# A fused graph-network kernel: adjacency chunks 2 to 27 loaded in pairs, 2048 columns of a row in one piece

**Profile.** One profiled execution on the slowest core, in us unless ns is written; L12 is line 12 of the kernel. 1 busy time (PEld: TensorE's weight loads), 2 busy tenths in 40 slices (PEclk: granted clock), 3 DMA queues, 4 the chain that ended last, 5 costly groups with the idle time before them and its releaser, 6 DMA issues. The chain is left out here.

```text
span 1558.1 us, 19404 instructions
## 1 busy us (share of the span) xinstructions
PE 1422.6 (91%) x6934; PEld 670.4 (43%) x6934; DVE 1092.0 (70%) x2432; ACT 978.1 (63%) x1534; POOL 116.1 (7%) x154
## 2 busy tenths in 40 slices
PE   0867697989999999999999987999999999999996
PEld 0433243444444444444444433444444444444443
DVE  3677667877877868768778657576667676666663
ACT  1333526457457556456456559787888788788873
POOL 2111011100110100100100021000000000000000
PEclk9999799999999999999999997999999999999998
DMA  9999999993979979967969311000000000100100
GB/s 133 138 126 116 126 110 119 128 114 49 117 96 99 106 69 123 83 68 96 84 67 119 28 62 47 8 28 28 28 28 28 28 28 28 55 28 28 35 1 15
DMA packets 87684, 109.60 MB, mean 70 GB/s; under 512 B 4960, under 2 KB 71072, under 8 KB 87584
## 3 DMA queue, kind: packets, MB, share of 16 engines
q0 software_dynamic: 67584, 67.12, 47.1%
q1 hardware_dynamic: 20000, 41.20, 8.0%
HBM read 296.49 MB, written 13.14 MB: 199 GB/s over the span
## 5 line engine op out<-in xcount | busy, mean ns | idle before, releaser
L1222 PE MATMUL ps<-pos_masks,tables 128*128 128x512 fp8e4 x2048 | 616.4, 383 | 39.2 <-DVE pos_masks L607 32.1
L1004 ACT ACTIVATE neg_masks<-e_row,cols 128x512 int8<-128x512 f32 x816 | 509.7, 708 | 110.9 <-PE ps L1222 46.3
L1222 PE MATMUL ps<-neg_masks,tables 128*128 128x512 fp8e4 x1632 | 492.1, 383 | 0.0
L1180 PE MATMUL ps<-edge_masks,tables 128*128 128x512 fp8e4 (+1 forms) x2048 | 464.1, 385 | 0.0
L1222 PEld LDWEIGHTS ps<-pos_masks,tables 128*128 128x128 f16 x2048 | 200.4, 99 | 285.9 <-issue 49.5
L1180 PEld LDWEIGHTS ps<-edge_masks,tables 128*128 128x128 f16 x2048 | 201.4, 99 | 233.3 <-issue 13.7
L1222 PEld LDWEIGHTS ps<-neg_masks,tables 128*128 128x128 f16 x1632 | 161.3, 99 | 197.7 <-issue 9.0
L605 DVE TENSOR_TENSOR neg_masks<-pos_masks,neg_masks 128x2048 uint16<-128x2048 uint16 x102 | 125.0, 1225 | 91.4 <-ACT neg_masks L1004 88.3
L589 DVE TENSOR_SCALAR edge_masks<-edges 128x512 uint16<-128x512 uint16 x512 | 123.4, 306 | 78.1 <-PE ps L1180 78.1
L589 DVE TENSOR_SCALAR pos_masks<-edges 128x512 uint16<-128x512 uint16 x512 | 114.2, 285 | 88.4 <-PE ps L1222 88.4
L992 ACT ACTIVATE edges<-ps 128x1024 uint8<-128x1024 bf16 x64 | 65.1, 1017 | 172.5 <-PE ps L1189 172.5
(11 more groups left out here) (133 smaller groups left out, 845.0 us busy)
## 6 DMA issues: line engine op xcount, KB each, us to landing
adj_in<-adj POOLq DMA_DIRECT2D x84, 512.0 KB, 12.2
tables<-adj POOLq DMA_DIRECT2D x28, 512.0 KB, 31.2
e_row<-e_scratch SPq DMA_DIRECT2D x34, 256.0 KB, 3.9
edges<-adj POOLq DMA_DIRECT2D x16, 512.0 KB, 11.9
part_scratch<-a_c_rows SPq DMA_DIRECT2D x18, 256.0 KB, 2.5
part_in<-part_scratch SPq DMA_DIRECT2D x18, 256.0 KB, 3.0
edges<-x SPq DMA_DIRECT2D x8, 512.0 KB, 6.6
x_rows<-x SPq DMA_DIRECT2D x8, 512.0 KB, 5.5
```

Of the source, the lines that this page charges most:

```text
L1004: ins = e.activation(gate_bufs[GATE[m]][:, n:n + GR].bitcast(I8), e1row[:, q % 2, :], ACT.Sign, bias=t2[:, JC * c + j:JC * c + j + 1])
L1180: ins = e.matmul(ps[:, h, :], v_hl[:, i, JC * c + j, :], U0[:, n:n + GR].bitcast(kind), start=c == 0 and j == 0 and i == 0, stop=c == NCH ...
L1222: ins = e.matmul(z_bank(q, k), tab[:, c, 2 * k + i, j, :], mask[:, n:n + GR].bitcast(F8A), start=first and j == 0 and i == 0, stop=final a ...
```

**Old kernel.**

| what | value |
|---|---|
| time, median of 3 runs | 1558.68 us (1557.68 to 1558.89) |
| the profiled execution's own time | 1559.72 us |
| its span in the trace | 1558.1 us |
| PE (TensorE) busy | 1422.6 us, 91% |
| DVE (VectorE) busy | 1092.0 us, 70% |
| ACT (ScalarE) busy | 978.1 us, 63% |
| DMA queue of GpSimd (adjacency) | 67584 packets, 67.12 MB, 47.1% of 16 engines |

**Computes.**

```python
def L0(V, adj, w1, w2, w3, bias):
    o1 = (adj == 1).astype(f32) @ (V @ w1)
    o2 = (adj == 2).astype(f32) @ (V @ w2)
    o3 = (adj == 3).astype(f32) @ (V @ w3)
    return o1 + o2 + o3 + bias

def L1(X, adj, W, b, we1, be1, we2, be2):
    h = X @ W.T + b
    e = (h @ we1 + be1) + (h @ we2 + be2).T
    e = where(e >= 0, e, 0.01 * e)
    attention = softmax(where(adj > 0, e, -9e15), axis=1)
    return attention @ h

x = layernorm(x + L0(x, adj, ...))    # x is 8192 x 128, float32
x = layernorm(x + L1(x, adj, ...))    # adj is 8192 x 8192, int32, values 0 and 1
```

**Patch.** Chunks 2 to 27 are loaded as 13 pairs. A DMA of a pair moves 2048 columns of a row in one piece (8 KB in memory, 2 KB on the chip), 512 rows of the stripe to a DMA as before. The memory of the four buffers is now two buffers of a pair each. Both halves of a pair's load are issued once the second chunk of the pair that held the buffer has been packed. Chunks 0 and 1 are still loaded each by itself, and from chunk 28 on nothing changes but the moment at which chunk 28 is asked for (after chunk 25, before after chunk 24). VectorE's operands in check_and_pack become strided for chunks below 28: four runs of 1024 bytes, 2048 bytes apart.

```diff
--- before.py
+++ after.py
@@ -93,13 +93,31 @@
 ADDS = [q for q in range(NQ) if PRIOR[q] is not None]
 
 
-HOME = [k % 4 if k < 28 else (0, 1, 4)[(k - 28) % 3] if k < 54 else k % 2 for k in range(K)]
-
-LAST = [max([p for p in range(k) if HOME[p] == HOME[k]], default=None) for k in range(K)]
-FILL = [HOME[:k + 1].count(HOME[k]) for k in range(K)]
-
-ASK = [max(-1 if p is None else p for p in LAST[:k + 1]) for k in range(K)]
-GUEST = {n: max(k for k in range(K) if HOME[k] == n) for n in (2, 3, 4)}
+
+TWIN = 28
+UNITS = [(0,), (1,)] + [(k, k + 1) for k in range(2, TWIN, 2)] + [(k,) for k in range(TWIN, K)]
+HOME = [2 * (k // 2 % 2) if k < TWIN else (0, 1, 4)[(k - TWIN) % 3] if k < 54 else k % 2 for k in range(K)]
+
+
+def held(n):
+
+    k = UNITS[n][0]
+    if 2 <= k < TWIN:
+        return k - 3 if k >= 4 else None
+    if k < TWIN + 2:
+        return TWIN - 3 if k >= TWIN else None
+    return max([p for p in range(TWIN, k) if HOME[p] == HOME[k]], default=None)
+
+
+LAST = [held(n) for n in range(len(UNITS))]
+
+ASK = [max(-1 if p is None else p for p in LAST[:n + 1]) for n in range(len(UNITS))]
+SIGNAL = [1 if k == 1 else HOME[k] for k in range(K)]
+FILL = [0] * K
+for n, unit in enumerate(UNITS):
+    for k in unit:
+        FILL[k] = 2 * sum(SIGNAL[u[0]] == SIGNAL[k] for u in UNITS[:n + 1])
+GUEST = {2: TWIN - 1, 3: TWIN - 1, 4: max(k for k in range(K) if HOME[k] == 4)}
 AFTER = 9
 AGAIN = (K, K + 1, K + 2)
 
@@ -237,16 +255,24 @@
         y_high, y_low = ps[:, 4, :], ps[:, 5, :]
         y_high_t, y_low_t = [y.rearrange("p (t c) -> p t c", t=GT) for y in (y_high, y_low)]
 
-        homes = [in_raw[:, 0:8192], in_raw[:, 8192:16384],
-                 tab_raw[:, 2 * 4 * JC * D:3 * 4 * JC * D].bitcast(U8),
-                 tab_raw[:, 3 * 4 * JC * D:4 * 4 * JC * D].bitcast(U8),
-                 E_raw[:, (NS - 1) * JB * P:]]
+        twins = [in_raw, tab_raw[:, 2 * 4 * JC * D:4 * 4 * JC * D].bitcast(U8)]
+        homes = {0: in_raw[:, 0:8192], 1: in_raw[:, 8192:16384], 4: E_raw[:, (NS - 1) * JB * P:]}
 
         gate_bufs = [GN[:, 0:4096], GN[:, 4096:8192],
                      yT[:, :, :].rearrange("p h i -> p (h i)").bitcast(U8)]
 
+        def half_of(unit, h):
+
+            k = unit[0]
+            if k < TWIN:
+                rows = twins[HOME[k] // 2][:, 8192 * h:8192 * (h + 1)].rearrange("p (b c) -> p b c", b=GT)
+                return rows if len(unit) == 2 else rows[:, :, (k % 2) * CC:(k % 2 + 1) * CC]
+            return homes[HOME[k]][:, 4096 * h:4096 * (h + 1)].rearrange("p (b c) -> p b c", b=GT)
+
         def half(k, h):
-            return homes[HOME[k]][:, 4096 * h:4096 * (h + 1)]
+            if k < TWIN:
+                return half_of((k - k % 2, k), h)[:, :, (k % 2) * CC:(k % 2 + 1) * CC]
+            return half_of((k,), h)
 
         def bits_of(S, c):
             n = (S * JB + c * JC) * P
@@ -357,7 +383,7 @@
             for v in range(1, NCH):
                 e.wait_ge(s_x, 16 * v)
                 if v > 1:
-                    e.wait_ge(s_adj[HOME[v - 2]], 32 * FILL[v - 2])
+                    e.wait_ge(s_adj[SIGNAL[v - 2]], 16 * FILL[v - 2])
                 x_piece(v)
             xg_load(0)
 
@@ -475,21 +501,22 @@
 
         @blk.gpsimd
         def _(e):
-            def load(k, h):
+            def load(n, h):
+                k = UNITS[n][0]
                 S, c = divmod(k, NCH)
-                if LAST[k] is None:
+                if LAST[n] is None:
                     if HOME[k] == 4:
                         e.wait_ge(s_vl, NCH)
                 elif h:
-                    e.wait_ge(s_p1, LAST[k] + 1)
+                    e.wait_ge(s_p1, LAST[n] + 1)
                 else:
-                    e.wait_ge(s_pk, LAST[k] + 1)
-                e.dma_start(half(k, h).bitcast(F8C).rearrange("p (b c) -> p b c", b=GT),
-                            block_rows(adj, S)[:, GT * h:GT * (h + 1), c * CC:(c + 1) * CC])\
-                    .then_inc(s_adj[HOME[k]], 16)
+                    e.wait_ge(s_pk, LAST[n] + 1)
+                e.dma_start(half_of(UNITS[n], h).bitcast(F8C),
+                            block_rows(adj, S)[:, GT * h:GT * (h + 1), c * CC:(c + len(UNITS[n])) * CC])\
+                    .then_inc(s_adj[SIGNAL[k]], 16)
 
             def loads(k):
-                for n in range(K):
+                for n in range(len(UNITS)):
                     if ASK[n] == k:
                         for h in range(2):
                             load(n, h)
@@ -560,23 +587,23 @@
                 e.tensor_tensor(x_in[:, sl, :], x_in[:, sl, :], v_hl[:, 0, sl, :], ALU.subtract).then_inc(s_vr, 1)
 
             def check_and_pack(k):
-                e.wait_ge(s_adj[HOME[k]], 32 * FILL[k])
+                e.wait_ge(s_adj[SIGNAL[k]], 16 * FILL[k])
                 a8, b8 = half(k, 0), half(k, 1)
                 a, bb = a8.bitcast(U32), b8.bitcast(U32)
-                w = CC // 4
                 e.scalar_tensor_tensor(a, bb, 4, a, ALU.logical_shift_right, ALU.bitwise_or).then_inc(s_p1, 1)
                 e.wait_ge(s_p1, k + 1)
                 e.wait_ge(s_seen, k + 1)
-                e.tensor_tensor(seen[:, :], seen[:, :], a8.bitcast(U16), ALU.bitwise_or).then_inc(s_seen, 1)
+                all_seen = seen[:, :].rearrange("p (b c) -> p b c", b=GT)
+                e.tensor_tensor(all_seen, all_seen, a8.bitcast(U16), ALU.bitwise_or).then_inc(s_seen, 1)
                 e.wait_ge(s_seen, k + 2)
-                low2 = a8[:, 0:2 * CC].bitcast(U16)
+                low2 = a8[:, 0:2, :].bitcast(U16)
                 e.tensor_scalar(low2, low2, 0x1111, None, ALU.bitwise_and).then_inc(s_half, 1)
                 e.wait_ge(s_half, k + 1)
-                e.scalar_tensor_tensor(a[:, 0:2 * w], a[:, 2 * w:], 0x22222222, a[:, 0:2 * w],
+                e.scalar_tensor_tensor(a[:, 0:2, :], a[:, 2:4, :], 0x22222222, a[:, 0:2, :],
                                        ALU.bitwise_and, ALU.bitwise_or).then_inc(s_p2, 1)
                 e.wait_ge(s_p2, k + 1)
                 ge(e, s_conv, k)
-                e.scalar_tensor_tensor(pk[:, :].bitcast(U32), a[:, w:2 * w], 2, a[:, 0:w],
+                e.scalar_tensor_tensor(pk[:, :].bitcast(U32), a[:, 1, :], 2, a[:, 0, :],
                                        ALU.logical_shift_left, ALU.bitwise_or).then_inc(s_pk, 1)
 
             def spread(dst, src, h):
```

**Predicted.** Adjacency loads set the pace up to chunk 11, then the packing chain, and TensorE is full from 480 us. 7 us late, 2 us absorbed and 0 to 1 us of stalls gave +5 us: 1564 us, range 1554 to 1573 us.

**Outcome.** Run time went up by 0.53%.

| kernel | median us | runs | ratio to before, 95% interval |
|---|---|---|---|
| before | 1558.89 (1557.68 to 1559.80) | 5 | |
| after | 1568.46 (1564.40 to 1569.72) | 5 | 1.0053 [1.0039, 1.0068] |

The change makes the kernel slower by 9.6 us by the medians and 8.2 us by the means (1567.13 against 1558.88 us), which is the 0.53% of the table. The profiled execution took 1569.72 us (span 1567.9 us), against 1559.72 us (span 1558.1 us) before.

What follows compares the result with a forecast made beforehand.

Steps and rivals of the forecast that it cites:

- Loads set the pace only up to chunk 11: First 360 us: VectorE waits for loads twelve times, 51.0 us, last at chunk 11 (141.06 us); then packing sets the pace.
- The longer piece saves 1 to 5 us, 2 in the sum: Adjacency loads: longer pieces save packets' fixed part, taken as 1 to 4% of a chunk's time, over twelve waited-for chunks.
- Chunk 12 is 7 us late, at 161 us: VectorE's packing: chunk 10 waits for chunk 11's data, about 139 us, so chunk 12 starts at 161 against 153.80 us.
- Some 2 us of the delay are absorbed later, in TensorE's gaps: Behind chunk 12: most of the 7 us delay reaches the end; 2 us are absorbed in TensorE's gaps.
- The buffers run closer and add 0 to 3 us, about 0 to 1 in the sum: Later pairs up to 26, 27: about four microseconds of slack remain at chunk 18; stalls add 0 to 3 us.
- The sum, 1564 us: Whole kernel: 7 us late, 2 us absorbed, 0 to 1 us of stalls, giving +5 us and 1564 us.
- The other side, a rate of loads over 8% higher: Loads: 8 KB pieces land chunk 11 ten or more microseconds earlier, about 1552 us; chance of faster 0.22.

**Why the prediction was right.**

**Main cause.** The change loses time because a pair is one grain. In the first 141 us the packing on VectorE waits for the adjacency loads, which run without a gap, and the first chunk of every pair now has to wait for the second. With that one wait added to the kernel before, and nothing else changed, it took 1569.71 us against 1559.46; the changed kernel took 1568.46 us. Asking for the loads in twos, tried alone, cost nothing (1558.42 us), and pairs loaded in short pieces were still slow (1566.28 us). With only chunks 14 to 27 in pairs the kernel took 1563.38 us: a little over half of the loss (5.1 us) comes from the early pairs, the rest (3.9 us) from the later ones.

- *Loads set the pace only up to chunk 11.* It held. VectorE's last wait for a load was before chunk 11 in the kernel before, 0.94 us at 141.06 us. Loading chunks 0 to 13 singly again brought the time from 1568.46 to 1563.38 us and chunk 12 from 164.21 to 154.33 us. The period of 9.9 us that was taken for all of these chunks holds only from chunk 6 on (91.23 us); chunks 1 to 6 came every 11.6 us (33.43 to 91.23 us for five).
- *The longer piece saves 1 to 5 us, 2 in the sum.* The forecast had no row for it. From chunk 8 on a chunk came every 9.83 us with long pieces (122.05 to 141.70 us for two) and every 9.90 us with 1024-column pieces in pairs (123.41 to 143.22 us for two). From chunk 1 to the data of chunk 11 the changed kernel took 105.87 us and the kernel before 107.63 us, 1.8 us less. So the 2 us were about met there, but they did not show: in the same trace chunks 0 and 1 were packed 2.3 and 2.4 us later than before. Whether the long pieces cause that late start is open. The loads were already at 4.19 MB in 9.9 us, 424 GB/s read. The Trainium skill, page "DMA: Bandwidth & Descriptors", section "Where 436 GB/s comes from", puts the fabric's ceiling at 435 GB/s, counted at the ports of the on-chip memory, and says that for loads from the chip's main memory a limit of about 358 GB/s binds. The 424 GB/s of this trace, with one core at work, are above the second figure, and here the measurement decides; they lie just under the first, but counted by bytes read, of which a quarter is written on the chip. The same page, section "Why small descriptors are slow (HBM only)", counts about three fixed cycles per packet beside one for each 32 bytes; by that an estimate for 4 KB going to 8 KB is 131 cycles going to 129.5 for each 4 KB, about 1%, and the traces' 0.8% agrees.
- *Chunk 12 is 7 us late, at 161 us.* The mechanism was right and the size was short: it was packed from 164.21 us, 10.4 us late. Chunk 10 was forecast for 139 us, which is 141.06 us less a saving of 2 us. It came at 141.70 us, since the loads gained 1.8 us but had started 2.4 us late. Slots 10 and 11 (from the packing of chunk 10 to that of chunk 12) took 9.0 and 13.5 us where 9.3 and 12.7 were counted.
- *Some 2 us of the delay are absorbed later, in TensorE's gaps.* The net came near it, 10.4 us at chunk 12 and 8.0 us at chunk 28 (375.07 against 367.07 us), but by two larger terms that partly cancel. Chunk 16 was only 5.6 us late, 4.3 us being absorbed where VectorE waits for TensorE between chunks 15 and 16 (7.8 us before, 3.2 us after), and then the later pairs brought 3.1 us back. That the net was met is in part luck. In the kernel with only the one wait added nothing was absorbed there (chunk 16 was 9.0 us late) and no later load was waited for, so that its time of 1569.71 us lies so near 1568.46 us is in part chance too. No run shows why the two differ between chunks 15 and 16.
- *The buffers run closer and add 0 to 3 us, about 0 to 1 in the sum.* The direction held, and the sum's term was too small. A pair was taken to land 21.3 us after it is asked for, with 4 us to spare. The pair 18, 19 took 22.8 us (215.22 to 237.99) and the pair 20, 21 took 26.7 us (232.95 to 259.69), and VectorE waited 1.66 and 1.48 us for them. With pairs in short pieces the two waits were 0.41 and 1.82 us. With the wait for the pair but early asking there was none, and with late asking alone there was none either: it takes both. With pairs from chunk 14 on alone the kernel took 1563.38 us against 1559.46. In that trace 0.87 us of it are the wait for chunk 20's load, and 1.7 us are more waiting for TensorE, whose granted clock was 0.83 in that stretch in place of 1.00. Whether the pairs cause the lower clock is open. The early and the later part roughly add up: 5.6 us late at chunk 16, 3.1 us of new waits, 9.1 us late at chunk 63.
- *The sum, 1564 us.* It came out 4.5 us short, 1568.46 us: 3.2 us at chunk 12, mostly the late start, the 3.1 us of waits for the later pairs, and 1.1 us between chunks 28 and 63 (8.0 to 9.1 us late), less the larger absorption.
- *The other side, a rate of loads over 8% higher.* It did not happen; the rate rose by 0.8%.

**What to carry to other kernels.**

Where an engine waits for a stream of loads that already runs without a gap, joining two loads into one keeps the rate and makes the first half wait for the second. The price is about one load's period once, at the end of the stretch in which loads set the pace: here 10.4 us at chunk 12, where the period was 9.9 us. What of it reaches the end depends on the waits behind. Before making pieces longer, divide the bytes read by the period of the loads; at 424 GB/s pieces of 8 KB in place of 4 KB won about 1%. If buffers have to be shared in pairs, a signal for each chunk keeps the time (asking in twos alone: 1558.42 us).

**What the runs showed of the hardware.**

- The loads turn int32 into one byte. 4.19 MB read and 1.05 MB written took 9.9 us whether the pieces were 4 KB or 8 KB in memory, within 0.8%. No run shows whether the bytes read or those written set this time.
- VectorE takes strided runs of 1024 bytes at the speed of contiguous ones: 1218 ns for 128x1024 uint32 both in the strided chunks and in the contiguous ones of the same kernel.
- TensorE took 7.07 us for 32 matmuls of 128x512 where its granted clock was 1.00 in the stretch of 10 us, and 8.76 us where it was 0.83. It had idled 2.38 and 2.20 us before them.
- One kernel's runs spread over several microseconds: 1556.40 to 1565.64 us in 26 runs of the kernel before, 1562.98 to 1571.12 us in 10 runs with pairs in short pieces. No run shows why.
